# 32-head attention: halves of K, Q and the maxima stacked in the contraction rows, both score sets as single fp32r passes

## The edit

Keys and queries are held as fp32r. A tile of contraction rows now holds four groups in each block of 32 rows: blocks 0, 1 and 2 repeat the projections, with the high half of K, the high half, and the low half, against the high half of Q, its low half, and the high half; the last block holds the negated maxima as a high and a low half. So K is projected twice (two tiles) and Q into eight tiles of 128 columns instead of four; the score matmuls of both sets take fp32r operands; the sums over the high and low halves happen in the contraction. The halves are made by ScalarE copies to fp32r and VectorE subtractions. Eight transposes of the maxima take the place of four, and two ScalarE copies of 32 rows put them into the queries, in place of one VectorE addition. `kexp` is gone, its successors lie in a new tile `halves` at the end of the arena, and the tables of times for L2 are new numbers.

```diff
-        ksel = sb("ksel", [P, 16])
+        ksel = sb("ksel", [P, 8])
...
         ARENA = 48700 - PAIRS
-        arena = sb("arena", [P, ARENA])
+        HALVES = 6656
+        with nc.sbuf_tensor("arena", [P, ARENA], F32) as arena:
+            pass
+        sb("arena_front", [P, ARENA - HALVES])
+        halves = sb("halves", [P, HALVES], F32R)
...
-        EXP_BANK = (1, 0)
+        EXP_BANK, TOP_BANK = (0, 1), (2, 3, 0, 1)
...
-        wq2, wk2, wkp2, wv2, wo2 = take(DC, D), take(DC, 64), take(DC, P), take(DC, 64), take(DC, D)
-        wqp2 = take(DC, 4, P)
+        wq2, wk2, wkp2, wv2, wo2 = take(DC, D), take(DC, 64), take(DC, 2, P), take(DC, 64), take(DC, D)
+        wqp2 = take(DC, 8, P)
         bo2 = take(D)
-        kexp = [take(8, P) for _ in range(PAIR)]
-        up_q, dn_q = take(DC, 1024, dt=I32), take(8, D, dt=I32)
-        up_s, dn_s = take(DC, 1024), take(8, D)
         up_w, dn_w = take(DC, 1024), take(8, D)
...
+        used[0] = ARENA - 8192
+        up_q, dn_q = take(DC, 1024, dt=I32), take(8, D, dt=I32)
+        up_s, dn_s = take(DC, 1024), take(8, D)
+        for p, w in enumerate(W):
+            n = p * HALVES // 2
+            w.keys = halves[:, n:n + 1024].rearrange("p (t g k) -> p t g k", t=2, g=4)
+            w.queries = halves[:, n + 1024:n + 2048].rearrange("p (t q) -> p t q", t=2)
+            w.k0 = halves[:, n + 2048:n + 2304].rearrange("p (t k) -> p t k", t=2)
+            w.tops = halves[:, n + 2304:n + 3328].rearrange("p (t n) -> p t n", t=8)
+            w.tops_f32 = arena[:, ARENA - HALVES + n + 2304:ARENA - HALVES + n + 3328].rearrange("p (t n) -> p t n", t=8)
+
...
-                pool.tensor_copy(wkp2[:, c, :].rearrange("p (j n) -> p j n", j=4)[:, :, 0:16],
-                                 wk2[:, c, :].rearrange("p (j n) -> p j n", j=4)).then_inc(s("padded"), 1)
-                for r in range(4):
-                    ins = pool.tensor_copy(wqp2[:, c, r, :].rearrange("p (j g d) -> p j g d", j=4, g=4)[:, :, 0:2, :],
-                                           wq2[:, c, :].rearrange("p (j g r d) -> p j g r d", j=4, g=2, r=4)[:, :, :, r, :])
+                for t in range(2):
+                    pool.tensor_copy(wkp2[:, c, t, 0:96].rearrange("p (b n) -> p b n", b=3),
+                                     wk2[:, c, 32 * t:32 * t + 32].unsqueeze(1).to_broadcast([P, 3, 32]))
+                    for r in range(4):
+                        ins = pool.tensor_copy(
+                            wqp2[:, c, 4 * t + r, 0:96].rearrange("p (b g d) -> p b g d", b=3, g=4),
+                            wq2[:, c, :].rearrange("p (g r d) -> p g r d", g=8, r=4)[:, 4 * t:4 * t + 4, r, :]
+                            .unsqueeze(1).to_broadcast([P, 3, 4, 8]))
                 ins.then_inc(s("padded"), 1)
 
...
-                pe.wait_ge(s("padded"), 6)
+                pe.wait_ge(s("padded"), 4)
                 pe.wait_ge(st("ct", p), of_turn(i, 16, 16 * (TURNS + 1)))
-                mm(b[3][:, 0:P], [(wkp2[:, c, :], w.ct[:, c, :]) for c in range(DC)]).then_inc(st("cross_k", p), 1)
+                for t in range(2):
+                    ins = mm(b[3][:, t * P:(t + 1) * P], [(wkp2[:, c, t, :], w.ct[:, c, :]) for c in range(DC)])
+                ins.then_inc(st("cross_k", p), 1)
                 mm(b[2][:, 0:64], [(w.ct[:, c, :], wv2[:, c, :]) for c in range(DC)]).then_inc(st("cross_v", p), 1)
                 yield
                 turn(i, p, "l2x_hn", w.hn, 0)
                 yield
                 pe.wait_ge(st("rows_moved", p), moved_nth(i, "l2x_hn"))
-                for r in range(4):
-                    ins = mm(b[1][:, r * P:(r + 1) * P], [(wqp2[:, c, r, :], w.hT[:, c, :]) for c in range(DC)])
-                ins.then_inc(st("cross_q", p), 1)
+                for t in range(2):
+                    for r in range(4):
+                        ins = mm(b[t][:, r * P:(r + 1) * P], [(wqp2[:, c, 4 * t + r, :], w.hT[:, c, :]) for c in range(DC)])
+                    ins.then_inc(st("cross_q", p), 1)
 
                 for k in range(8):
                     yield
-                    a, j = k // 4, k % 4
+                    t, r = k // 4, k % 4
                     if k == 0:
+                        pe.wait_ge(st("cross_values", p), nth(i, 1, TURNS))
                         pe.wait_ge(st("cross_keys", p), nth(i, 1, TURNS))
-                        pe.wait_ge(st("cross_qs", p), nth(i, 1, TURNS))
-                    if k == 2:
-                        pe.wait_ge(st("cross_values", p), nth(i, 1, TURNS))
-                    if a:
-                        pe.wait_ge(st("gqa_max", p), eighth(i, j))
-                    r, half = j, 4 * a
-                    ins = pe.matmul(b[j][:], w.big2[:, r * P:(r + 1) * P],
-                                    kexp[p][:, half:half + 4, :], start=True, stop=True)
-                    ins.then_inc(st("gqa_s", p), 1)
-                yield
-                pe.wait_ge(st("gqa_max", p), eighth(i, 7))
-                for r in range(4):
-                    ins = pe.transpose(b[0][:, r * P:(r + 1) * P], w.big2[:, 512 + r * P:512 + (r + 1) * P], ident[:])
-                ins.then_inc(st("cross_wide0", p), 1)
+                        pe.wait_ge(st("cross_qs", p), nth(i, 2, TURNS))
+                    if k == 3:
+                        pe.wait_ge(st("cross_qs", p), nth(i, 2, TURNS + 1))
+                    if k >= 4:
+                        pe.wait_ge(st("gqa_max", p), nth(i, 4, 8 * TURNS + k - 4))
+                    pe.matmul(b[TOP_BANK[k % 4]][:], w.queries[:, t, r * P:(r + 1) * P], w.keys[:, t, :, :],
+                              start=True, stop=True).then_inc(st("gqa_s", p), 1)
+                yield
+                pe.wait_ge(st("cross_wide0", p), nth(i, 1, TURNS))
+                for t in range(2):
+                    for r in range(4):
+                        ins = pe.transpose(b[t][:, r * P:(r + 1) * P], w.tops_f32[:, 4 * t + r, :], ident[:])
+                    ins.then_inc(st("cross_wide1", p), 1)
 
                 def scores(f):
-                    g = 2 * (f % 4) + f // 4
-                    if f == 0:
-                        pe.wait_ge(st("cross_wide1", p), nth(i, 1, TURNS))
-                    if f >= 2:
+                    if f < 2:
+                        pe.wait_ge(st("split_q", p), nth(i, 4, 2 + f))
+                    else:
                         pe.wait_ge(st("gqa_exp", p), eighth(i, f - 2))
-                    pe.matmul(b[EXP_BANK[f % 2]][:], kexp[p][:, g, :], w.big2[:, 0:512], start=True, stop=True)\
+                    pe.matmul(b[EXP_BANK[f % 2]][:], w.keys[:, f // 4, f % 4, :], w.queries[:, f // 4, :], start=True, stop=True)\
                         .then_inc(st("gqa_pT", p), 1)
 
                 def values(f):
                     pe.wait_ge(st("gqa_exp", p), eighth(i, f))
...
+                act.wait_ge(st("cross_k", p), nth(i, 1, TURNS))
+                copy(w.k0, b[3][:, 0:D].rearrange("p (t k) -> p t k", t=2)).then_inc(st("split_k", p), 1)
                 act.wait_ge(st("cross_v", p), nth(i, 1, TURNS))
-                copy(w.v[:, 0:D].rearrange("p (g d) -> p g d", g=8)[:, :, 0:8], b[2][:, 0:64].rearrange("p (g d) -> p g d", g=8)).then_inc(st("cross_values", p), 1)
+                copy(w.v[:, 0:D].rearrange("p (g d) -> p g d", g=8)[:, :, 0:8], b[2][:, 0:64].rearrange("p (g d) -> p g d", g=8))\
+                    .then_inc(st("cross_values", p), 1)
                 yield
                 moved(i, p, "l2x_hn", b[0][:, 0:D], flat(w.hT))
                 yield
-                act.wait_ge(st("cross_q", p), nth(i, 1, TURNS))
-                copy(w.big2[:, 0:512], b[1][:], float(8 ** -0.5)).then_inc(st("cross_qs", p), 1)
+                for t in range(2):
+                    act.wait_ge(st("cross_q", p), nth(i, 2, TURNS + t))
+                    copy(w.queries[:, t, :], b[t][:], float(8 ** -0.5)).then_inc(st("split_q", p), 1)
+                for t in range(2):
+                    yield
+                    act.wait_ge(st("cross_wide1", p), nth(i, 2, TURNS + t))
+                    copy(w.queries[96:128, t, :], b[t][96:128, :]).then_inc(st("split_q", p), 1)
...
-                dve.wait_ge(st("cross_k", p), nth(i, 1, TURNS))
-                for g in range(8):
-                    ins = dve.tensor_scalar(kexp[p][:, g, :], b[3][:, 0:P], ksel[:, g:g + 1], ksel[:, 8 + g:9 + g], ALU.mult, ALU.add)
+                dve.wait_ge(st("split_k", p), nth(i, 1))
+                K.after(K.done(dve.tensor_tensor(w.k0[64:96], b[3][64:96, 0:D].rearrange("p (t k) -> p t k", t=2),
+                                                 w.k0[64:96], ALU.subtract)))
+                for g in range(4):
+                    ins = dve.tensor_scalar(w.keys[:, :, g, :], w.k0, ksel[:, g:g + 1], ksel[:, 4 + g:5 + g], ALU.mult, ALU.add)
                 ins.then_inc(st("cross_keys", p), 1)
+                for t in range(2):
+                    yield
+                    dve.wait_ge(st("split_q", p), nth(i, 4, t))
```

(65 more changed lines are left out.)

## The computation

```python
HEADS, GROUPS, GROUP_HEADS, HEAD_DIM = 32, 8, 4, 8
qh = (q @ Wq.T).reshape(N, S_, HEADS, HEAD_DIM).transpose(0, 2, 1, 3)
kh = (k @ Wk.T).reshape(N, S_, GROUPS, HEAD_DIM).transpose(0, 2, 1, 3)
vh = (v @ Wv.T).reshape(N, S_, GROUPS, HEAD_DIM).transpose(0, 2, 1, 3)
kh = jnp.repeat(kh, GROUP_HEADS, axis=1)
vh = jnp.repeat(vh, GROUP_HEADS, axis=1)
score = jnp.einsum('bhqd,bhkd->bhqk', qh, kh) / math.sqrt(HEAD_DIM)
attn = jax.nn.softmax(score, axis=-1)
out = jnp.einsum('bhqk,bhkd->bhqd', attn, vh)
out = out.transpose(0, 2, 1, 3).reshape(N, S_, EMBED)
return out @ Wfc.T + bfc
```

## Baseline

| | before |
|---|---|
| time, median of 3 runs | 1786.85 us (1784.52 to 1788.52) |
| the profiled execution: time, span | 1786.04 us, 1784.1 us |
| mean granted TensorE clock | 0.902 |
| PE busy | 1415.7 us (79%) |
| VectorE (DVE) busy | 1125.3 us (63%) |
| ScalarE (ACT) busy | 544.9 us (31%) |
| chain that ended last, by engine | PE 60%, issue 18%, DVE 16%, ACT 3%, POOL 2% |

### One profiled run, no edit

The page is one execution under the profiler, slowest core; times in us unless marked ns, Lnnn a source line. Parts: engine busy times, 40 slices in busy tenths (PEclk is TensorE's granted clock), DMA queues, the critical chain, the costliest instruction groups (busy, mean ns, idle before and its releaser), DMA issues.

```text
span 1784.1 us, 20534 instructions
## 1 busy us (share of the span) xinstructions
PE 1415.7 (79%) x6680; PEld 988.1 (55%) x6680; DVE 1125.3 (63%) x2692; ACT 544.9 (31%) x1311; POOL 331.9 (19%) x278
## 2 busy tenths in 40 slices
PE   3388873888737887478869999998878796986998
PEld 2155551556415654256558888884442535455887
DVE  6875648755487545866367777784372625436777
ACT  2244431544215432263322322321212121121322
POOL 1020010200112001110054454420010101005441
PEclk9699995999859997699979999998989898997999
DMA  9300000000000000000081111110000000000110
GB/s 307 107 7 0 1 1 0 6 0 0 1 0 6 0 0 1 0 0 0 0 216 48 50 44 47 32 44 1 7 0 6 0 0 6 0 0 27 45 35 24
DMA packets 59356, 47.62 MB, mean 27 GB/s; under 512 B 6896, under 2 KB 56464, under 8 KB 58672
## 3 DMA queue, kind: packets, MB, share of 16 engines
q1 hardware_dynamic: 59312, 47.16, 8.8%
HBM read 46.09 MB, written 1.05 MB: 26 GB/s over the span
## 4 chain that ended last, share of the span: by engine, by line
PE 60%; issue 18%; DVE 16%; ACT 3%; POOL 2%; DMA 0%; DVEq 0%; SPq 0%; POOLq 0%
PE bank L673 41%; PE bank L849 5%; PE bank L1002 4%; PE bank L1009 3%; PE bank L987 3%; ACT pairs L1076 2%; POOL pairs L611 2%; PE bank L834 1%; DVE pairs L1564 1%; DVE pairs L1339 1%; DVE pairs L1345 1%; DVE pairs L1338 1%; PE bank L698 1%; DVE pairs L1576 1%; DVE pairs L1468 1%
## 5 line engine op out<-in xcount | busy, mean ns | idle before, releaser
L673 PE MATMUL bank<-parts 128*128 128x512 f32 (+1 forms) x2400 | 427.5, 341 | 19.2 <-DVE arena L1690 13.4
L673 PEld LDWEIGHTS bank<-parts 128*128 128x128 f32 x2400 | 375.5, 193 | 71.0 <-DVE arena L1690 14.2
L1076 ACT ACTIVATE pairs<-bank 128x512 f32<-128x512 f32 (+4 forms) x280 | 149.9, 553 | 550.6 <-PE bank L673 210.7
L611 POOL TENSOR_TENSOR pairs<-pairs,neg_half 128x1 f32<-128x1 f32 x104 | 61.8, 594 | 1138.6 <-DVE pairs L1346 1138.6
L673 PE MATMUL bank<-arena,pairs 128*128 128x512 f32 (+3 forms) x640 | 225.3, 503 | 30.6 <-ACT pairs L1076 21.6
L673 PE MATMUL bank<-pairs 128*128 128x128 f32 (+1 forms) x704 | 175.7, 393 | 15.4 <-ACT pairs L1076 10.6
L673 PEld LDWEIGHTS bank<-arena,pairs 128*128 128x128 f32 (+1 forms) x640 | 112.3, 182 | 122.4 <-issue 72.3
L1722 DVE SCALAR_TENSOR_TENSOR x_sb<-bank,arena,x_sb 128x256 f32<-128x256 f32 x400 | 165.9, 478 | 21.1 <-PE bank L673 19.7
L849 PE MATMUL bank<-arena,pairs 128*128 128x256 f32 x512 | 121.4, 386 | 18.8 <-ACT pairs L1076 18.8
L579 POOL TENSOR_TENSOR parts<-arena,ones 128x768 fp32r<-128x768 f32 x50 | 93.4, 1869 | 199.3 <-PE bank L673 192.1
L673 PEld LDWEIGHTS bank<-pairs 128*128 128x128 f32 x704 | 103.7, 211 | 45.8 <-issue 31.1
(11 more groups left out here) (171 smaller groups left out, 1783.8 us busy)
## 6 DMA issues: line engine op xcount, KB each, us to landing
arena<-L_ffn_weg SPq DMA_DIRECT2D x32, 128.0 KB, 2.2
arena<-L_ffn_weu SPq DMA_DIRECT2D x32, 128.0 KB, 2.3
arena<-L_ffn_wed SPq DMA_DIRECT2D x32, 128.0 KB, 2.3
arena<-L_ffn_W SPq DMA_DIRECT2D x2, 1024.0 KB, 5.9
arena<-ctx SPq DMA_DIRECT2D x16, 128.0 KB, 2.2
arena<-L_xattn_Wq SPq DMA_DIRECT2D x1, 2048.0 KB, 14.5
arena<-L_xattn_Wo SPq DMA_DIRECT2D x1, 2048.0 KB, 17.2
arena<-L_ffn_wq SPq DMA_DIRECT2D x1, 2048.0 KB, 10.6
```

Source lines behind the costliest of these rows:

```text
L611: ins = pool.tensor_tensor(w.st[:, 2:3], w.st[:, 1:2], neg_half[:, 0:1], ALU.pow)
L673: ins = pe.matmul(o, l, r, start=(k == 0), stop=(k == len(pairs) - 1))
L1076: return act.activation(o, src, ACT.Copy, scale=scale)
```

## Timing with the edit

The edit saved 3.0% of the run time.

| | before | after |
|---|---|---|
| time, median of 4 runs | 1785.68 us (1782.79 to 1788.52) | 1731.9 us (1728.88 to 1736.02) |
| ratio, 95% interval | | 0.970 [0.967, 0.973] |
| profiled execution: span | 1784.1 us | 1727.6 us |
| mean granted TensorE clock | 0.902 | 0.901 |
| PE busy | 1415.7 us | 1350.8 us |

What follows compares the result with a forecast made beforehand. TensorE was taken to set the pace of attention. Removed 20.6 us less added work left net 12.1 us a turn, 48 us in four turns; 1786.85 - 48 + 5 exposed gave about 1743 us, range 1727 to 1763.

Steps and rivals of the forecast that it cites:

- The first term: Attention turns of L2: 32 score matmuls a turn each lose 0.645 us of TensorE time, 82.6 us in four turns.
- the second: Attention turns: wider projections and more transposes add 8.5 us a turn, 34 us in all, plus 5 us exposed.
- Removed: Attention score matmuls: 32 a turn fall from 0.89 to 0.245 us each, taking 20.6 us a turn off TensorE.
- Added: TensorE in attention: doubled Q projection 5.7 us a turn, second K tile and more transposes about 2.8 us.
- exposed handoffs: Attention turns: lone maxima reductions, Q's split and the maxima's longer way leave 1.25 us a turn exposed, 5 us in all.
- the price of a record: Q projection: 32 records take 5.7 us, 0.18 us each; the added K projection and transposes were priced the same.
- The strongest way to the other side: Attention part: thinner TensorE work lets the clock fall to 1.2 GHz, ending near 1875 us; chance of slower 0.04.

## Looking back

### Why the prediction was right, and where its terms missed

The prediction was 1743 us, 43 us faster, in a range of 1727 to 1763 us; measured were 1731.9 us, 53.8 us faster. Its mechanism, that TensorE sets the pace of the attention and that shorter score matmuls come off the end, is what the runs show. The sum was 82.6 us removed, less 39 us for what is added and exposed; the runs give 65.8 us removed, less 17.4 us, plus 5.8 us for the order. The first term was 16.8 us too large, the second 21.6 us, the third was missing. The first two errors nearly cancel, and that the time fell well inside the range is in part this luck.

The main cause of the gain is the length of the score matmuls. With everything of the change kept but the operands of both score sets in float32, the kernel took 1797.7 us; with fp32r it takes 1731.9 us. So the 128 shorter matmuls are worth 65.8 us, which is more than the whole gain. Going from the kernel before in three steps, each between two measured kernels: the new order of steps alone 1786.2 to 1780.3 us (-5.8), the rest of the change with float32 scores 1780.3 to 1797.7 us (+17.4), fp32r in place of float32 1797.7 to 1731.9 us (-65.8).

- *Removed: 32 matmuls a turn at 0.645 us, 82.6 us in four turns.* The time of one is nearly right: one step of the exp stretch (a score matmul and a value matmul) fell from 2.01 to 1.39 us, 0.62 us. The 0.645 us were a little too large, because the 7.11 us for eight float32 matmuls in a row include the end of the last one; the next group starts 6.95 us after the first (1220.81 to 1227.76 us), 0.87 us a matmul. The whole came to 65.8 us: with only the matmuls for the row maxima back in float32 the kernel took 27.8 us more, with only those for exp 34.7 us more, where the term says 41 us for each. In the traces TensorE's work falls by 77.0 us between float32 and fp32r, 0.60 us a matmul, and 7.9 us of that come back as idle time, of which 6.3 us are waits for VectorE at the maxima (4.9 to 9.3 us before the transposes of the maxima, none to 1.9 us before the maxima matmuls). In a row a float32 matmul took 0.89 us and an fp32r one 0.245 us, a ratio of 3.6. The Trainium skill, FP8 and Floating Point Precision, section TensorE Precision Notes, says that true FP32 takes four passes through the array; the measured ratio is near that.
- *Added: 8.5 us a turn, 34 us in all, and 5 us for exposed handoffs.* This step missed most in relation to its size: with float32 scores and the new order held fixed, the rest of the change costs 17.4 us in place of 39. In the traces of these two kernels 12.9 us of that lie in the four turns, 1.3 us just ahead of them and 3.5 us ahead of the first expert stage, where both run the same instructions, so that the true price may be nearer 14 us. The step that was mis-sized is the price of a record, 0.18 us: it is the mean of a turn's two Q projections, of which the first ran at half the clock (16 records in 3.78 us at a granted clock of 0.50, the lower level of 1.2 GHz) and the second at full clock (1.95 us, 0.12 us each). In the four turns the groups that hold the added records grew by 12.7 us for 128 records of the Q projection and by 3.5 us for 32 transposes, 0.10 and 0.11 us each. With 96 of the added projection records left out the kernel took 8 to 11 us less, about 0.1 us each: most of that work is on the path, as the prediction had it. The 5 us for exposed handoffs have the right size by a balance: TensorE's idle time in the four turns grew by 4.1 us, which is 4.4 us less by the new order, 0.5 us more by what was added and 7.9 us more by the shorter matmuls.
- *The order of the steps* had no term in the sum; the other sequence's work was only said to fill most of the new gaps. With the old tables of times put back, the changed kernel took 1745.0 us, 13.1 us more than with the new ones, and in the kernel before the new tables were worth 5.8 us. With the old tables the gain is 38.2 us (1783.1 to 1745.0), and 43 us would have been too much instead of too little. The trace of the first turn shows where the difference arises: with the new order the second sequence's maxima are done among the first one's exp steps, and 1.9 us pass between the two sequences' value matmuls; with the old order they stand behind, and 7.1 us pass. No run moved that piece alone.
- *The strongest way to the other side*, a lower granted clock for the attention part, did not come about: 0.93 in the four turns against 0.92 before, and 1.00 from the first exp to the end of the first turn. TensorE is still busy for 43.6 of the first turn's 50.8 us.
- What stays open: the ratios have intervals of 0.2 to 0.3% to either side, so that each of the three steps is known to some 5 us, and the order's worth depends on the length of the score matmuls (5.8 us with float32, 13 to 16 us with fp32r), so that the split between order and matmuls has no single answer. The four turns are shorter by 63.7 us in the two traces, the medians by 53.8 us, and the 5.4 us of it that lie ahead of the first expert stage are not explained. Whether another order could fill the remaining 67 us of TensorE's idle time was not tried.

### What to carry to other kernels

Where TensorE is busy for nine tenths of a stretch, stacking high and low halves in unused contraction rows replaces a float32 matmul (0.89 us here for 128x512) by one fp32r matmul (0.245 us), and the price is the wider projections before it. Take that price from records in an undisturbed row at full clock, not from a group's mean that holds a stretch at half clock. When the matmuls get shorter, gaps appear that an order made for the long ones does not fill: make the order anew with the change, and credit it separately.

### What the runs showed of the hardware that was not expected

Reductions of a PSUM bank of 128x512 take 0.69 us each when alone, but four in a row took 2.48 us, 0.62 us each. An fp32r matmul of 128x512 that stands between two value matmuls holds the next one up by 0.43 us (1243.72 to 1244.15) and a float32 one by 1.05 us (1247.78 to 1248.83), where in rows of them the next follows after 0.245 us (193.0 us for 787 in the experts' part) and 0.87 us: both pay about 0.2 us for the alternation, so the difference between them stays. The part of the kernel ahead of the first expert stage, with the same instructions in the same order, reached its end at times up to 5.4 us apart in different executions (904.7 to 910.1 us); a difference of that size between two single traces says nothing certain on a change behind it.
